# First attention of a two-layer block: Q with K and V with the output projection joined, the loads inside its block, rows in three transfers

## The chip, the cores and the metric

The program runs on one core of a Trainium2 chip. A core has TensorE (matrix products; PE in the profile, PEld for its weight loads), VectorE (DVE), ScalarE (ACT), GpSimd (POOL) and SyncE (SP), which here only issues transfers. The metric is the device time of one execution in microseconds; of each kernel several runs are made and the median counts.

## The reference, cut to what matters

The network has four steps, each with a layer norm ahead and a residual behind: attention, a mixture of 12 experts, a second attention over 4096 fixed keys, a mixture of 8 experts. The change touches only the first, on x of 4 batches by 512 rows by 256 columns, all in fp32:

```
scale = 1.0 / jnp.sqrt(jnp.asarray(x.shape[-1], x.dtype))
Q = jnp.einsum('bsd,de->bse', x, W_q)
K = jnp.einsum('bsd,de->bse', x, W_k)
V = jnp.einsum('bsd,de->bse', x, W_v)
scores = jnp.einsum('bqe,bke->bqk', Q, K) * scale
attn = jax.nn.softmax(scores, axis=-1)
out = jnp.einsum('bqk,bke->bqe', attn, V)
return jnp.einsum('bse,ed->bsd', out, W_o)
```

Here x is the normalized input, there is one head of width 256, and the weights are 256 by 256. The result is added to x. The layer norm of the sum goes to the router of the 12 experts.

## The kernel before

The rows of x lie in SBUF as 16 tiles of 128 rows. A batch is four tiles (`TB`), and a *lane* works on one batch: lane one has banks 0 to 3 of the eight PSUM banks, lane two banks 4 to 7. There are two passes (`it`), each with a pair of batches. A kernel is a sequence of blocks; in a block each engine has its own program, written out by hand, with waits on semaphores between them, and at its end all engines wait for each other.

The first block holds the loads on SyncE (x in two transfers of 8 tiles, `load_x`, with the weights between and behind them) and the constants: identity, index rows and masks on GpSimd, their casts on VectorE. The second block is the attention. In it, for each pass and lane:

- VectorE and GpSimd normalize the rows (`norm_stats`, `norm_pool`, `norm_apply`: xn), TensorE transposes xn against the identity (`norm_tensor`), ScalarE copies the result from PSUM to xnT (`norm_scalar`).
- TensorE computes Q and K transposed (`project`, 4 matmuls of 512 columns each) and V (8 of 256 columns, rows in partitions). ScalarE takes Q to qT with the scale, VectorE takes K to kT and V to v.
- `scores`: 8 matmuls of 512 columns. VectorE takes the negative maximum of each row, ScalarE the exponential and its sum (pm, rsum).
- `turn_probs`: 16 transposes of pm; VectorE and ScalarE copy two tiles each to pT.
- `weigh`: 8 matmuls of 512 columns, with v as the stationary operand, giving the output transposed; ScalarE copies it to oT (the same place as qT).
- `output`: 8 matmuls of 256 columns with Wo. VectorE multiplies with the reciprocal sums and adds to x (`add_result`).
- A second ("late") normalization of the sum, its transposes (`turn_late`), its store to DRAM by SyncE, and the `router` of the experts: 8 matmuls of 12 columns for each lane.

In the second pass the first pass's late transposes and routers stand on TensorE between the projections and the scores. SyncE loads the experts' second weights (w2all), half of them in each pass, the second half behind the stores of the late rows. Behind the attention follows the routing on VectorE, and the experts.

## Time and profile before

| | us |
|---|---|
| median of 3 runs | 2114.28 |
| lowest and highest of them | 2111.88, 2115.38 |
| profiled execution, span from first to last instruction | 2123.9 |
| end of the first block (VectorE's first instruction in the attention) | 12.41 |
| Q of lane one, first pass | 22.27 |
| scores of the first pass | 44.34 |
| end of the last router matmul of the first attention | 164.51 |

The page gives no time for the profiled execution beside its span. TensorE is busy for 92% of the span, VectorE for 74%, ScalarE for 63%. A matmul in fp32 shows as two records on PE, a transpose as one. Rows of a timeline merge equal instructions; the length of a merged row runs to the modelled end of its last instruction, so where rows stand directly behind each other, the difference of their starts is the price of a group. The clock column is the share of the full TensorE clock that was granted; its two levels here are 1.2 and 2.4 GHz. The level ahead of the trace's first record of the clock is not in that column, and is read from how long the matmuls take.

### The profile page before, as it was taken

What the parts mean: (1) busy time and instruction counts of PE and PEld (TensorE: products, weight loads), DVE (VectorE), ACT (ScalarE), POOL (GpSimd) and SP (SyncE); (2) the same over time, 40 slices, a digit from 0 to 9 for tenths busy, and PEclk for the clock granted to TensorE, in tenths of its full rate; (3) what the DMA queues carried; (4) which work ended last, traced back from release to release, by engine and by line L of the source; (5) the groups of instructions that cost most, each with busy time, mean ns of one, the idle gap of its engine ahead of it and who ended that gap; (6) DMA issues with size and microseconds to landing.
All of it is one profiled execution on the core that took longest, in us unless ns stands there. A gap on an engine that the chain in (4) does not pass through costs nothing. (4 is left out here: it accounts for less than half of the span.)

```text
span 2123.9 us, 40427 instructions
## 1 busy us (share of the span) xinstructions
PE 1959.5 (92%) x15916; PEld 987.3 (46%) x15916; DVE 1564.4 (74%) x2062; ACT 1346.4 (63%) x2652; POOL 332.1 (16%) x331
## 2 busy tenths in 40 slices
PE   6993999996669999999999999999999999989986
PEld 3653989994323333333333333333333333446664
DVE  2537112213789999999999999999999999825434
ACT  1220444441037878888888888888888888763222
POOL 0001334431210100000000000000000000002562
PEclk9995999997569999999999999999999999989999
DMA  4201767766540313102222102221112000001224
GB/s 147 94 21 64 231 219 257 259 212 133 132 31 17 58 47 42 20 15 37 30 37 24 20 22 29 30 39 23 20 36 66 10 8 8 17 26 38 72 82 159
DMA packets 168417, 150.45 MB, mean 71 GB/s; under 512 B 89594, under 2 KB 136678, under 8 KB 167462
## 3 DMA queue, kind: packets, MB, share of 16 engines
q1 hardware_dynamic: 158822, 122.16, 24.5%
q0 software_dynamic: 9408, 25.70, 3.8%
q8 instruction: 128, 2.10, 0.4%
q14 instruction: 59, 0.48, 0.1%
HBM read 108.30 MB, written 32.37 MB: 66 GB/s over the span
## 5 line engine op out<-in xcount | busy, mean ns | idle before, releaser
L1102 DVE TENSOR_REDUCE maxp<-banks 128x2 f32<-128x1024 f32 x1024 | 1236.5, 1222 | 29.6 <-PE banks L1096 29.5
L1811 ACT ACTIVATE pring<-banks 128x512 f32<-128x512 f32 x2048 | 1111.2, 597 | 195.2 <-PE banks L1676 74.4
L1691 PE MATMUL banks<-pring,vcur 128*17 128x256 f32 x8192 | 641.3, 387 | 9.0 <-ACT osb L1805 8.1
L1676 PE MATMUL banks<-qst,kst 50*128 50x512 f32 x2048 | 511.0, 496 | 0.0
L1096 PE MATMUL banks<-kst,qst 50*128 50x512 f32 x2048 | 421.1, 409 | 37.8 <-DVE maxp L1102 18.3
L1676 PEld LDWEIGHTS banks<-qst,kst 50*128 50x128 f32 x2048 | 192.1, 184 | 429.3 <-ACT pring L1811 408.1
L1691 PEld LDWEIGHTS banks<-pring,vcur 128*17 128x17 f32 x8192 | 138.9, 95 | 379.6 <-issue 191.9
L822 ACT ACTIVATE hT<-banks,b 128x128 f32<-128x128 f32 x295 | 107.8, 368 | 189.7 <-PE banks L758 174.3
L1096 PEld LDWEIGHTS banks<-kst,qst 50*128 50x128 f32 x2048 | 197.6, 190 | 60.1 <-DVE maxp L1102 38.9
L960 DVE TENSOR_SCALAR yo<-banks,wblock 128x256 f32<-128x256 f32 x59 | 28.5, 484 | 224.9 <-PE banks L767 224.9
L1648 POOL TENSOR_TENSOR osb<-osb,pairs 64x512 f32<-64x512 f32 x31 | 39.5, 1273 | 715.9 <-DMA pairs<-osb 715.9
L758 PE MATMUL banks<-xgT,w1r 128*128 128x128 f32 x1180 | 144.7, 278 | 2.4 <-ACT hT L822 1.4
L758 PEld LDWEIGHTS banks<-xgT,w1r 128*128 128x128 f32 x1180 | 138.8, 194 | 3.7 <-ACT hT L822 2.2
L767 PE MATMUL banks<-w2all,hT 128*128 x590 | 137.8, 381 | 0.0
L767 PEld LDWEIGHTS banks<-w2all,hT 128*128 128x128 f32 x590 | 107.6, 190 | 15.0 <-issue 2.7
L1653 POOL TENSOR_TENSOR osb<-osb,pairs 64x512 f32<-64x512 f32 x31 | 39.6, 1277 | 443.0 <-DMA pairs<-reciprocals 443.0
L711 POOL DMA_INDIRECT expert_rows<-yo,target_i x59 | 61.4, 1041 | 159.5 <-DVE yo L960 154.5
L2154 PE MATMUL banks<-wgu,xgT 128*128 x156 | 54.8, 475 | 7.6 <-DVE hs L2412 4.1
L2402 DVE COPY xgT<-banks 128x256 f32<-128x256 f32 x39 | 16.5, 424 | 44.4 <-PE banks L2167 29.2
L2197 PE MATMUL banks<-wd,hT 88*128 x156 | 41.9, 391 | 5.5 <-DVE hT L2418 5.1
L2072 POOL DMA_INDIRECT expert_rows<-yo,target_i x39 | 38.8, 995 | 37.3 <-ACT yo L2260 30.4
L2247 ACT ACTIVATE sg<-banks 128x176 f32<-128x176 f32 x39 | 12.4, 318 | 47.7 <-PE banks L2154 25.9
(326 smaller groups left out, 1284.8 us busy)
## 6 DMA issues: line engine op xcount, KB each, us to landing
w1r<-in_L_ffn_w SPq DMA_DIRECT2D x59, 640.0 KB
kst<-key_parts SPq DMA_DIRECT2D x18, 512.0 KB
key_parts<-ksp SPq DMA_DIRECT2D x32, 256.0 KB
w2all<-in_L_ffn_w SPq DMA_DIRECT2D x12, 640.0 KB, 7.8
qst<-query_parts SPq DMA_DIRECT2D x90, 64.0 KB
kf<-in_kT SPq DMA_DIRECT2D x16, 256.0 KB
vcur<-in_v SPq DMA_DIRECT2D x16, 256.0 KB, 8.9
yb<-expert_rows SPq DMA_DIRECT2D x8, 512.0 KB, 7.2
```

The source lines that it names most:

```text
L711: nc.gpsimd.indirect_dma_start(placed, bass.IndirectOffsetOnAxis(ap=target_i[:, b:b + 1], axis=0), yo[b % YO][:], None).then_inc(y_out[b % ...
L758: mm = nc.tensor.matmul(ps[:, HB + n % HR, 0:P], w1r[b % W1R][:, k, i * P:(i + 1) * P], xgT[b % 2][:, k, :], start=(k == 0), stop=(k == KD ...
L767: mm = nc.tensor.matmul(ps[:, YB + b % 2, 0:D], hT[b % 2][:, i, :], w2all[:, bass.ds(e, 1), i, :].rearrange("p o d -> p (o d)"), start=(i ...
L822: nc.scalar.activation(hT[b % 2][:, i, :], ps[:, HB + n % HR, 0:P], ACT.Relu, bias=b1[:, bass.ds(e * NI + i, 1)]).then_inc(h_taken, 1)
L1096: mm = nc.tensor.matmul(ps[:, base + r, :], qst[i][rows, hp, qt * P:(qt + 1) * P], keys[rows, hp, kb * 512:(kb + 1) * 512], start=True, st ...
L1102: return nc.vector.tensor_reduce(maxp[:, :, hp, qt, kb], ps[:, base:base + 2, :], X, ALU.max)
L1653: nc.gpsimd.tensor_tensor(osb[0:2 * VR], osb[0:2 * VR], bc[:], ALU.mult).then_inc(out_done, 1)
L1676: nc.tensor.matmul(ps[:, score_bank(n), :], kst[g % 2][rows, h, kt * P:(kt + 1) * P], qst[i][rows, h, :], start=True, stop=True).then_inc( ...
L1691: mm = nc.tensor.matmul(ps[VR * j:VR * j + VC, 7, cols], vcur[g % 2][:, 2 * m + j // 2, 2 * h + j % 2, :], pring[:, (G % 2) * HG + j, cols ...
L1811: nc.scalar.activation(pring[:, n % (2 * HG), :], ps[:, score_bank(n), :], ACT.Exp, scale=float(DH) ** -0.5).then_inc(exp_done, 1)
L2154: mm = nc.tensor.matmul(ps[:, bank, 0:2 * H1], xgT[b % 2][:, k, :], wgu[:, k, bass.ds(experts[b], 1)].rearrange("p o g h -> p (o g h)"), s ...
L2197: mm = nc.tensor.matmul(ps[:, 5 + u % 2, 0:D], hT[u % 2][0:HC, c, :], wd[:, bass.ds(e, 1), c, :].rearrange("p o d -> p (o d)"), start=(c = ...
```

## The change

Three things change, all in the first two blocks of before.

The weights are joined. The scores are (xn Wq)(xn Wk)^T = xn (Wq Wk^T) xn^T, and the result is P (xn Wv) Wo = P (xn (Wv Wo)). So the kernel turns Wq, Wk and Wv with 12 transposes (`turn_weights`), copies them from PSUM, multiplies Wq Wk^T and Wv Wo with 8 matmuls of 256 columns (`join_weights`), and ScalarE takes the products to wqk (with the scale) and wvo. From then on `project` computes T = xn wqk (tT, taken by ScalarE) and v = xn wvo (taken by VectorE); the scores are T against xnT; `weigh` has pT as the stationary operand and v as the moving one, 16 matmuls of 256 columns, and gives the output rows at once. K, kT, oT and `output` are gone.

The first block is gone: its programs stand as `load_inputs`, `set_constants` and `copy_constants` at the head of the attention block's programs, with no wait of all engines between. GpSimd waits for VectorE's constant before it normalizes.

The rows of x come in three transfers, of 4, 4 and 8 tiles, the first ahead of the four weights of 256 by 256, the others behind them.

In before TensorE's program begins as follows (xn is the normalized input, wq, wk and wv the weights, ident the identity, banks the PSUM):

```order
L373 UNCONDITIONAL_BRANCH
L180 MATMUL banks<-ident,xn 128x128 x16
L378 MATMUL banks<-xnT,wq 128x512 x4
L378 MATMUL banks<-xnT,wk 128x512 x4
L394 MATMUL banks<-wv,xnT 128x256 x8
L378 MATMUL banks<-xnT,wq 128x512 x4
L378 MATMUL banks<-xnT,wk 128x512 x4
L394 MATMUL banks<-wv,xnT 128x256 x8
```

In the change it begins with the weights' transposes and the two products, and lane two's transposes stand behind them:

```order
L385 MATMUL banks<-ident,wq 128x128 x4
L385 MATMUL banks<-ident,wk 128x128 x4
L385 MATMUL banks<-ident,wv 128x128 x4
L180 MATMUL banks<-ident,xn 128x128 x8
L395 MATMUL banks<-wkT,wqT 128x256 x4
L401 MATMUL banks<-wo,wvT 128x256 x4
L180 MATMUL banks<-ident,xn 128x128 x8
L414 MATMUL banks<-xnT,wqk 128x512 x4
L421 MATMUL banks<-wvo,xnT 128x256 x8
L414 MATMUL banks<-xnT,wqk 128x512 x4
L421 MATMUL banks<-wvo,xnT 128x256 x8
```

Of three projections for a lane two are left, and 20 small instructions stand ahead of the first of them.

From the scores to the second pass TensorE has in before (pm is the exponentials, pT their transposes, qT holds oT here):

```order
L411 MATMUL banks<-kT,qT 128x512 x16
L419 MATMUL banks<-ident,pm 128x128 x32
L428 MATMUL banks<-pT,v 128x512 x12
L437 MATMUL banks<-wo,qT 128x256 x8
L428 MATMUL banks<-pT,v 128x512 x4
L180 MATMUL banks<-ident,xn 128x128 x8
L437 MATMUL banks<-wo,qT 128x256 x8
L180 MATMUL banks<-ident,xn 128x128 x8
```

and in the change:

```order
L438 MATMUL banks<-xnT,tT 128x512 x16
L446 MATMUL banks<-ident,pm 128x128 x32
L456 MATMUL banks<-v,pT 128x256 x16
L180 MATMUL banks<-ident,xn 128x128 x8
L456 MATMUL banks<-v,pT 128x256 x16
L180 MATMUL banks<-ident,xn 128x128 x8
```

The output's 16 matmuls are gone, the weigh step has twice the matmuls with half the columns, and no lane's work stands inside the other's.

The diff, cut to its core:

```diff
-                tiles = slice(h * NT // 2, (h + 1) * NT // 2)
+                tiles = (slice(0, TB), slice(TB, 2 * TB), slice(2 * TB, NT))[h]
...
+            def load_inputs(sp):
+                load_x(sp, 0)
+                for w, n in ((wq, "L0_attn_W_q"), (wk, "L0_attn_W_k"), (wv, "L0_attn_W_v"), (wo, "L0_attn_W_o")):
+                    sp.dma_start(w[:], a[n].rearrange("(k p) e -> p k e", p=P)).then_inc(qkv_in, 16)
+                load_x(sp, 1)
+                load_x(sp, 2)
+                for w, n in ((wr, "L0_ffn_Wr"), (wp1, "L0_ffn_Wp1"), (wqt, "wqT"), (wot, "woT")):
+                    sp.dma_start(w[:], a[n].rearrange("(k p) e -> p k e", p=P)).then_inc(load_w, 16)
...
+                        load_inputs(sp)
...
+                        set_constants(pool)
+                        pool.wait_ge(setup_done, 4)
...
-                        def project(L, w, bank, done):
+                        def turn_weights():
+
+                            pe.wait_ge(setup_done, 2)
+                            for n, w in enumerate((wq, wk, wv)):
+                                pe.wait_ge(qkv_in, 16 * 4)
+                                for m in range(KD):
+                                    for k in range(KD):
+                                        mm = nc.tensor.transpose(ps[:, WEIGHT_BANKS[n], m * D + k * P:m * D + (k + 1) * P],
+                                                                 w[:, k, m * P:(m + 1) * P], ident[:])
+                                mm.then_inc(w_turned, 1)
+
+                        def join_weights():
+
+                            pe.wait_ge(wT_act, 1)
+                            pe.wait_ge(wT_dve, 1)
+                            for k in range(KD):
+                                for m in range(KD):
+                                    mm = nc.tensor.matmul(ps[:, 7, k * D:(k + 1) * D], wqT[:, m, k * P:(k + 1) * P], wkT[:, m, :],
+                                                          start=(m == 0), stop=(m == KD - 1))
+                            mm.then_inc(wqk_mm, 1)
+                            pe.wait_ge(wT_act, 2)
+                            for k in range(KD):
+                                for m in range(KD):
+                                    mm = nc.tensor.matmul(ps[:, 6, k * D:(k + 1) * D], wvT[:, m, k * P:(k + 1) * P], wo[:, m, :],
+                                                          start=(m == 0), stop=(m == KD - 1))
+                            mm.then_inc(wvo_mm, 1)
+
+                        def project(L, it):
+                            B = L.bank
+                            pe.wait_ge(L.taken, KD * (it + 1))
+                            if it:
+                                pe.wait_ge(L.x_done, TB * it)
+                            else:
+                                pe.wait_ge(wqk_taken, 1)
                             for m in range(KD):
                                 for k in range(KD):
-                                    mm = nc.tensor.matmul(ps[:, bank + m, :], w[:, k, m * P:(m + 1) * P], L.xnT[:, k, :],
+                                    mm = nc.tensor.matmul(ps[:, B + 2 + m, :], wqk[:, k, m * P:(m + 1) * P], L.xnT[:, k, :],
                                                           start=(k == 0), stop=(k == KD - 1))
-                                mm.then_inc(done, 1)
-
-                        def qkv(L, it):
-                            B = L.bank
-                            pe.wait_ge(L.taken, KD * (it + 1))
-                            pe.wait_ge(qkv_in, 16 * 3)
-                            if it:
-                                pe.wait_ge(L.x_done, TB * it)
-                            project(L, wq, B + 2, L.q_mm)
-                            project(L, wk, B, L.k_mm)
+                                mm.then_inc(L.t_mm, 1)
+                            if it == 0:
+                                pe.wait_ge(wvo_taken, 1)
                             for i in range(TB):
-                                if i % 2 == 0:
-                                    pe.wait_ge(L.q_taken, KD * it + i // 2 + 1)
                                 for k in range(KD):
-                                    mm = nc.tensor.matmul(ps[:, B + 2 + i // 2, (i % 2) * D:(i % 2 + 1) * D],
-                                                          L.xnT[:, k, i * P:(i + 1) * P], wv[:, k, :],
+                                    mm = nc.tensor.matmul(ps[:, B + i // 2, (i % 2) * D:(i % 2 + 1) * D],
+                                                          L.xnT[:, k, i * P:(i + 1) * P], wvo[:, k, :],
                                                           start=(k == 0), stop=(k == KD - 1))
                                 if i % 2:
                                     mm.then_inc(L.v_mm, 1)
 
                         def scores(L, it):
 
-                            pe.wait_ge(L.k_taken, KD * (it + 1))
+                            pe.wait_ge(L.t_taken, KD * (it + 1))
                             if it:
                                 pe.wait_ge(L.late.taken, KD * it)
                             for i in range(TB):
-                                if i >= 2:
-                                    pe.wait_ge(L.v_taken, 2 * it + i - 1)
+                                if i < 2:
+                                    pe.wait_ge(L.v_taken, 2 * it + i + 1)
                                 if i == 2 and it:
                                     pe.wait_ge(L.z_done, it)
                                 for m in range(KD):
-                                    mm = nc.tensor.matmul(ps[:, L.bank + i, :], L.qT[:, m, i * P:(i + 1) * P], L.kT[:, m, :],
+                                    mm = nc.tensor.matmul(ps[:, L.bank + i, :], L.tT[:, m, i * P:(i + 1) * P], L.xnT[:, m, :],
                                                           start=(m == 0), stop=(m == KD - 1))
...
-                        def weigh(L, it, m):
+                        def weigh(L, it):
 
                             pe.wait_ge(L.pT_dve, 2 * (it + 1))
                             pe.wait_ge(L.pT_act, 2 * (it + 1))
-                            for kb in range(TB):
-                                mm = nc.tensor.matmul(ps[:, L.bank + m, :], L.v[:, kb, m * P:(m + 1) * P], L.pT[:, kb, :],
-                                                      start=(kb == 0), stop=(kb == TB - 1))
-                            mm.then_inc(L.pv_mm, 1)
-
-                        def output(L, it):
-                            pe.wait_ge(L.o_taken, KD * (it + 1))
-                            pe.wait_ge(load_w, 16 * WEIGHTS)
                             for i in range(TB):
-                                for m in range(KD):
+                                for kb in range(TB):
                                     mm = nc.tensor.matmul(ps[:, L.bank + 2 + i // 2, (i % 2) * D:(i % 2 + 1) * D],
-                                                          L.oT[:, m, i * P:(i + 1) * P], wo[:, m, :],
-                                                          start=(m == 0), stop=(m == KD - 1))
+                                                          L.pT[:, kb, i * P:(i + 1) * P], L.v[:, kb, :],
+                                                          start=(kb == 0), stop=(kb == TB - 1))
                                 if i % 2:
-                                    mm.then_inc(L.proj_mm, 1)
+                                    mm.then_inc(L.pv_mm, 1)
 
                         def turn_late(L, it):
                             if it + 1 < PAIRS_OF_BATCHES:
-                                pe.wait_ge(L.k_taken, KD * (it + 2))
+                                pe.wait_ge(L.v_taken, 2 * (it + 2))
...
+                        turn_weights()
                         norm_tensor(pe, 0, one)
+                        join_weights()
                         norm_tensor(pe, 0, two)
                         for it in range(PAIRS_OF_BATCHES):
-                            qkv(one, it)
-                            qkv(two, it)
+                            project(one, it)
+                            project(two, it)
...
-                            weigh(one, it, 0)
-                            weigh(one, it, 1)
-                            weigh(two, it, 0)
-                            output(one, it)
-                            weigh(two, it, 1)
+                            weigh(one, it)
                             if it + 1 < PAIRS_OF_BATCHES:
                                 norm_tensor(pe, it + 1, one)
-                            output(two, it)
+                            weigh(two, it)
...
+                        act.wait_ge(w_turned, 1)
+                        nc.scalar.copy(wqT[:].rearrange("p k d -> p (k d)"), ps[:, WEIGHT_BANKS[0], :]).then_inc(wT_act, 1)
+                        act.wait_ge(w_turned, 3)
+                        nc.scalar.copy(wvT[:].rearrange("p k d -> p (k d)"), ps[:, WEIGHT_BANKS[2], :]).then_inc(wT_act, 1)
                         for it in range(PAIRS_OF_BATCHES):
-                            for L in lanes:
+                            for c, L in enumerate(lanes):
                                 if it:
-                                    act.wait_ge(L.v_mm, 2 * it)
+                                    act.wait_ge(L.score_mm, TB * it)
                                 norm_scalar(act, it, L)
+                                if it == 0 and c == 0:
+                                    act.wait_ge(wqk_mm, 1)
+                                    nc.scalar.activation(wqk[:].rearrange("p k d -> p (k d)"), ps[:, 7, :], ACT.Copy,
+                                                         scale=scale).then_inc(wqk_taken, 1)
+                                    act.wait_ge(wvo_mm, 1)
+                                    nc.scalar.copy(wvo[:].rearrange("p k d -> p (k d)"), ps[:, 6, :]).then_inc(wvo_taken, 1)
                             for L in lanes:
                                 for m in range(KD):
-                                    act.wait_ge(L.q_mm, KD * it + m + 1)
-                                    if it:
-                                        act.wait_ge(L.proj_mm, 2 * it)
-                                    nc.scalar.activation(L.qT[:, m, :], ps[:, L.bank + 2 + m, :], ACT.Copy,
-                                                         scale=scale).then_inc(L.q_taken, 1)
+                                    act.wait_ge(L.t_mm, KD * it + m + 1)
+                                    nc.scalar.copy(L.tT[:, m, :], ps[:, L.bank + 2 + m, :]).then_inc(L.t_taken, 1)
...
-                            for L in lanes:
-                                for m in range(KD):
-                                    act.wait_ge(L.pv_mm, KD * it + m + 1)
-                                    nc.scalar.copy(L.oT[:, m, :], ps[:, L.bank + m, :]).then_inc(L.o_taken, 1)
...
+                        copy_constants(dve)
                         dve.wait_ge(x_loaded[0], 16)
-                        for c, L in enumerate(lanes):
-                            norm_vector(dve, 0, rows_of(0, c), L)
+                        norm_vector(dve, 0, rows_of(0, 0), lanes[0])
+                        dve.wait_ge(w_turned, 2)
+                        nc.vector.tensor_copy(wkT[:].rearrange("p k d -> p (k d)"), ps[:, WEIGHT_BANKS[1], :]).then_inc(wT_dve, 1)
+                        dve.wait_ge(x_loaded[1], 16)
+                        norm_vector(dve, 0, rows_of(0, 1), lanes[1])
                         for it in range(PAIRS_OF_BATCHES):
                             for L in lanes:
-                                for m in range(KD):
-                                    dve.wait_ge(L.k_mm, KD * it + m + 1)
-                                    nc.vector.tensor_copy(L.kT[:, m, :], ps[:, L.bank + m, :]).then_inc(L.k_taken, 1)
                                 for j in range(2):
                                     dve.wait_ge(L.v_mm, 2 * it + j + 1)
-                                    nc.vector.tensor_copy(L.v[:, 2 * j:2 * j + 2, :], ps[:, L.bank + 2 + j, :]).then_inc(L.v_taken, 1)
+                                    nc.vector.tensor_copy(L.v[:, 2 * j:2 * j + 2, :], ps[:, L.bank + j, :]).then_inc(L.v_taken, 1)
```

## Rows read from the trace of the kernel before

**Rows 1.** The profile's page, its first line.

```profile
span 2123.9 us, 40427 instructions
```

**Rows 2.** Windows by stage: stretch, its length, each engine's busy time, clock, DMA share, GB/s.

```profile
0.00:165.00 165.00, 141.32 (x512) 88.35 (x512) 62.94 (x175) 36.00 (x73) 10.10 (x23) 0.96 0.27 84
165.00:640.00 475.00, 380.82 (x2428) 312.13 (x2428) 201.08 (x402) 148.47 (x374) 142.54 (x139) 0.83 0.61 172
640.00:1900.00 1260.00, 1251.00 (x12118) 453.45 (x12116) 1203.90 (x1191) 1099.78 (x2039) 87.95 (x70) 1.00 0.17 29
```

**Rows 3.** Timeline, 0 to 40 us: start, length, engine, line, operation, [idle before <-releaser].

```profile
0.81 0.46 SPq L267 DMA_DIRECT2D x<-in_x  x1
...
2.45 0.63 SPq L275 DMA_DIRECT2D wv<-in_L_attn_W_v  x1
...
3.64 2.22 SPq L278 DMA_DIRECT2D wo<-in_L_attn_W_o  x1
...
11.54 0.43 SPq L284 DMA_DIRECT2D bp<-in_L_ffn_bp  x1
...
12.41 1.41 DVE L149 BATCH_NORM_STATS2 stats<-x 128x6 f32<-128x256 f32 x4 [9.71 <-PEq L270]
...
15.60 1.38 DVE L161 TENSOR_SCALAR xn<-x,meanvar,rstd 128x256 f32<-128x256 f32 x4 [1.17 <-POOL rstd L170]
...
16.07 1.97 PE L180 MATMUL banks<-ident,xn 128*128 128x128 f32 x8 [16.07 <-DVE xn L161]
...
20.51 1.57 PEld L180 LDWEIGHTS banks<-ident,xn 128*128 128x128 f32 x8 [2.87 <-DVE xn L161]
...
22.27 5.02 PE L378 MATMUL banks<-xnT,wq 128*128 128x512 f32 x8
...
27.13 3.60 PE L378 MATMUL banks<-xnT,wk 128*128 128x512 f32 x8
```

**Rows 4.** DMA issues of the first 30 us: count, size, median us to landing.

```profile
wv<-in_L_attn_W_v SPq DMA_DIRECT2D x1, 256.0 KB, 6.1
```

**Rows 5.** Line 267, the two loads of x: issue to landing.

```profile
DMA to landing us min/median/max: 5.6/7.0/8.5
```

**Rows 6.** Timeline of TensorE, 40 to 100 us.

```profile
40.89 3.62 PE L394 MATMUL banks<-wv,xnT 128*128 128x256 f32 x16
44.34 13.90 PE L411 MATMUL banks<-kT,qT 128*128 128x512 f32 x32
58.07 3.73 PE L419 MATMUL banks<-ident,pm 128*128 128x128 f32 x32
...
71.94 3.62 PE L437 MATMUL banks<-wo,qT 128*128 128x256 f32 x16
...
83.22 1.04 PE L180 MATMUL banks<-ident,xn 128*128 128x128 f32 x8
84.09 3.60 PE L378 MATMUL banks<-xnT,wq 128*128 128x512 f32 x8
```

**Rows 7.** Timeline of TensorE, 100 to 200 us.

```profile
106.94 3.81 PE L454 MATMUL banks<-wr,pm 128*128 128x12 f32 x32 [0.29 <-ACT pm L175]
110.60 15.61 PE L411 MATMUL banks<-kT,qT 128*128 128x512 f32 x32
126.04 3.72 PE L419 MATMUL banks<-ident,pm 128*128 128x128 f32 x32
...
147.63 3.72 PE L437 MATMUL banks<-wo,qT 128*128 128x256 f32 x16 [0.68 <-ACT qT L521]
...
155.91 1.97 PE L180 MATMUL banks<-ident,pm 128*128 128x128 f32 x8 [3.69 <-DVE pm L161]
157.67 6.84 PE L454 MATMUL banks<-wr,pm 128*128 128x12 f32 x32
```

**Rows 8.** Timeline of VectorE, 40 to 100 us.

```profile
69.64 1.38 DVE L161 TENSOR_SCALAR xn<-x,meanvar,rstd 128x256 f32<-128x256 f32 x4 [1.12 <-POOL rstd L170]
...
75.59 0.88 DVE L541 SCALAR_TENSOR_TENSOR x<-banks,rrec,x 128x256 f32<-128x256 f32 x2 [0.78 <-PE banks L437]
```

More of the change, by code:

```diff
@@ L83, in build @@
         wqt = sb("wqt", [P, KD, D])
-        x_loaded = [sem(f"x_loaded{h}") for h in range(2)]
+        x_loaded = [sem(f"x_loaded{h}") for h in range(3)]
         setup_done, qkv_in, load_w = sem("setup_done"), sem("qkv_in"), sem("load_w")
@@ L261, in build @@
             wq, wk, wv, wo = (sb(n, [P, KD, D], F32, early) for n in ("wq", "wk", "wv", "wo"))
[L262 removed]
+            wqT, wkT, wvT, wqk, wvo = (sb(n, [P, KD, D], F32, early) for n in ("wqT", "wkT", "wvT", "wqk", "wvo"))
+            WEIGHTS = 10
             def load_x(sp, h):
[L266 removed]
+                tiles = (slice(0, TB), slice(TB, 2 * TB), slice(2 * TB, NT))[h]
                 sp.dma_start(x[:, tiles, :], a["x"].rearrange("(t p) d -> p t d", p=P)[:, tiles, :]).then_inc(x_loaded[h], 16)
[L270 to L314 removed]
@@ L580, in _ @@
                             take_logits0(c, PAIRS_OF_BATCHES - 1)
-                attn1_used = [s for L in lanes for s in L.norm_sems + L.late.norm_sems + L.attn_sems]
+                attn1_used = [s for L in lanes for s in L.norm_sems + L.late.norm_sems + L.attn_sems] + weight_sems
             early.close()
```

100 lines of the change are left out of this document (45 added, 55 removed).

## The prediction

> **What bounds the kernel now.** I read the page first, for where the span lies, then the windows by stage, then the order of time of each engine in the first 165 us, the only stretch that the change touches. The reader is to see in the windows that TensorE is busy 141 of the first 165 us [rows 2], and in the timelines that from 22.27 us on it runs from one matmul straight into the next until its last router: each row starts where the row ahead of it leaves off, and the idle times are fractions of a microsecond, 0.68 us the largest before the tail of the stage [rows 3, 6, 7]. So first attention is bound by the count of TensorE passes, and what is taken from there comes off the time. The chain of waits on the page tells only of the last stage. Ahead of 22.27 us nothing but loading and normalizing happens: VectorE has its constants done and then stands idle for 9.71 us, until 12.41 us [rows 3], although the first rows of x land at 0.81 + 5.6 = 6.4 us [rows 3, 5]. What holds it is the end of the first block, which waits for SyncE to have issued its last small load (11.54 + 0.43 us) [rows 3].
>
> An fp32 matmul shows as two records. At the full clock one of 512 columns takes 13.73 us / 16 = 0.858 us (scores, from 44.34 to 58.07), one of 256 columns 3.45 us / 8 = 0.431 us (V, from 40.89 to 44.34) [rows 6]. Half the columns, half the time.
>
> **Passes removed.** For each of four batches, K goes: 4 matmuls of 512 columns, 3.43 us (the row of 27.13 us, 3.60 with its drain) [rows 3]. The output projection goes: 8 of 256 columns, 3.45 us [rows 6]. T takes Q's place and V' = xn (Wv Wo) takes V's, shape for shape. Weighing changes from 8 matmuls of 512 columns (6.86 us) to 16 of 256 (6.90 us). So 4 x (3.43 + 3.45 - 0.04) = 27.4 us. With the output projection its wait for ScalarE's copies of oT goes, idle for 0.68 us once [rows 7]. Sum in the steady part: 28.1 us.
>
> The weigh step now loads a stationary 128x128 tile for every 256 columns, where it loaded one for every 512. V and the output projection have just that shape, and their 16 records take 3.62 us with the drain, 0.216 us each [rows 6], with no idle time ahead of a matmul: the loads are hidden there, and I cost them at nothing. The Trainium skill (TensorE: Matmul & The Clock Gate, Part 3, "What overlaps and what doesn't") says that a weight load runs beside a matmul in flight only when it goes to another row group; all these tiles use all rows. By that rule no load would be hidden in the new weigh step; the case is a rival below.
>
> **The start.** SyncE, GpSimd and VectorE do their loads and constants inside the attention block. The first x transfer is 4 tiles, half as long; weights are 0.7 us for 256 KB (wv lands at 2.45 + 6.1 = 8.55 us, the three weights between it and x at 6.4 us take 2.1) [rows 3 to 5]. So x lands at about 6.4 - 1.4 = 5.0 us, and the four weights, which PE waits for together, at 5.0 + 4 x 0.7 = 7.8 us, the second x at 9.2 us. In before SyncE stood 2.22 us on wo [rows 3], behind 2.75 MB of transfers; now wo follows after 1.25 MB, and in before the second x went out after 1.75 MB without a stall, so I count none. Then, step by step:
> - VectorE starts lane one at 5.0 us; from its first statistics to the first transpose it takes 16.07 - 12.41 = 3.66 us, to the whole of xn 4.6 us [rows 3]: xn is there at 9.6 us, before TensorE wants it.
> - TensorE turns wq, wk, wv from 7.9 us: 12 transposes by 1.57 / 8 = 0.196 us at the low clock, 1.2 GHz [rows 3], to 10.2 us; then xn of lane one, 8 transposes, to 11.8 us.
> - The copies of the turned weights (0.6 to 0.7 us each) end at 9.8 (wqT), 10.7 (wkT) and 11.2 us (wvT), ahead of 11.8 us: hidden by the transposes. Without that cover they would cost one copy, 0.7 us. Behind VectorE's new wait for the turned wk stands lane two's normalization: 10.7 + 4.6 = 15.3 us, needed at 17.0.
> - Joining: Wq Wk^T is 4 matmuls of 256 columns at the low clock, twice 0.431, so 3.45 us, to 15.25 us. In before Q's four matmuls took 4.86 us up to K's instead of 3.43 [rows 3]: after the transposes the clock was still low, and it rose to 2.4 GHz within them. I take the same here, a rise near the end of the first product, so Wv Wo runs at the full clock: 1.72 us, to 17.0 us.
> - Lane two's transposes, 0.87 us, to 17.85 us. ScalarE takes wqk by 15.9 and wvo by 17.8 us; behind those two waits on ScalarE stand lane two's xnT copies (to 19.2 us), needed at 24.7. All are hidden; the added copies would else cost 0.6 us each.
> - T and V' of both lanes, 4 x 3.44 = 13.8 us, to 31.6 us, where the scores start. In before they start at 44.34 us [rows 6]: 12.7 us earlier. Two K projections, 6.9 us, are in the 28.1 already; the start alone gives 5.9 us, net of the joining.
>
> **Sum.** 28.1 + 5.9 = 34.0 us. After the stage everything starts relative to its end, and the code is the same. The profiled execution's span is 2123.9 us [rows 1], 9.6 us above the median of the runs, 2114.28, and the page shows nothing around it; 34.0 us is so small a share that a difference or a ratio gives the same to 0.2 us. 2123.9 - 34.0 = 2089.9 us for a span, and 2114.28 - 34.0 = **2080.3 us** for the time.
>
> **What comes late next.** TensorE has work all through, so side engines matter where they pass it. VectorE ends the next pair's normalization at 71.02 us, 12.95 us after the scores [rows 6, 8]; now at 45.3 + 13 = 58.3 us; adding lane one's result (2 x 0.88 us) [rows 8] ends at 60 us, T of the next pair wants it at 64.3 us. The late norms follow, 4.6 us each as at the start, with lane two's result between: to 70.9 us, and only then VectorE copies V' of lane one (four copies, 2.8 us, the last bound by V' itself at 78.2 us). TensorE waits for them ahead of the late transposes, about 0.2 us. The second half of w2all follows the late rows on SyncE's queue and moves with them.
>
> **Bounds of what the trace does not show.** (a) The clock at the start: low to the end of the joining and into T as into Q before costs 1.72 + 0.7 + 1.43 = 3.8 us more; high already at 7.9 us gives 1.73 + 20 x (0.196 - 0.109) = 3.5 us back (0.109 from the 0.87 us of 8 transposes, 83.22 to 84.09 [rows 6]). (b) The weights' landing: a stall on wo again, 2.2 us late; without wo's own 0.7 us, that much early. (c) The routers: 32 records take 3.81 us at the high clock and 6.84 at the low one [rows 7], and the scores after the first router took 15.4 us (110.60 to 126.04) instead of 13.73: if the shorter stage keeps the clock, the tail gives 3.0 + 0.9 and the middle 1.7 us. I take them unchanged: the routers and the gaps ahead of them are the same instructions.
>
> **The rivals.**
> - Low clock through the joining (a): 34.0 - 3.8 = 30.2, so 2084.1 us. For it: the transposes of before did not raise the clock; against: in before it rose within the first projection, and the joining is as long. 0.10.
> - The loads come late (b): 2082.5 us. 0.06.
> - The clock stays up in a router stretch: 3.9 more, 2076.4 us. For it: the low clock there began only after TensorE had idled 3.69 us ahead of the last transposes, a close thing; against: the gap stays. 0.09.
> - Weight loads not hidden in weighing: 128 records by the 0.196 us of a weight load [rows 3] = 25.1 us, 2105.4 us; by the page's rule above this is what would come. The rows of V, where they are hidden, speak against it. 0.02.
> - The work is cut but the path is not: if VectorE and ScalarE set the pace of this stage, only the start's 5.9 us come, 2108.4 us. Against: 141 busy of 165 us. 0.02.
> - Slower: the mixture stage from 165 to 640 us runs at a mean clock of 0.83 with TensorE busy 381 of 475 us [rows 2]. It swings between the two levels, and how it does so may hang on when it starts. Work by clock there is 475 x 0.83 = 394; from a mean of 394 / 509 = 0.775 on, the stretch is 34 us longer and the gain is gone; at 0.76 it is 44 us longer: 2124 us. Nothing in the rows shows such a swing, and the runs of before lie within 3.5 us. 0.02.
>
> The forecast itself has 0.69. Its own range is 2077 to 2084 us (runs' scatter, 1 us on the landing, half of (a)). For 8 in 10 I take in the two neighbours on either side and the runs' scatter: **2072 to 2087 us**. Below 0.2% (4.2 us) no change can be told from none in this kernel. Faster by more: 0.97, within: 0.01, slower: 0.02.
>
> **What would show it.** Right: first transposes of weights near 8 us, T of lane one from 17.9 us, scores from 31.6 us, the second pair's T near 64 us, the last router's end near 130 us instead of 164.5; weigh rows of 32 records in 6.9 us; the stretch behind as long as before. Wrong: TensorE idle between the weight transposes and the joining, records of 0.4 us in weighing, T of the second pair waiting for VectorE's additions, or a later stage that is longer.

## The result, and the profile after

The changed kernel took 2073.16 us in the median of its first 4 runs (2067.43 to 2076.55), against 2113.52 us of before; the ratio is 0.982 (0.9801 to 0.984). With more runs of both beside each other it was 2072.03 against 2109.67 us, ratio 0.9826 (0.981 to 0.9842), which is 33 to 40 us less; one run of before, of 4129.93 us, is far from all others and left out. The forecast was 2080.3 us, 34.0 us less.

The profiled execution of after: its page's first two lines, then windows by stage, cut where the stages now begin, to set beside [rows 1, 2].

```profile
span 2068.8 us, 40386 instructions
...
PE 1925.2 (93%) x15912; PEld 979.8 (47%) x15912; DVE 1558.7 (75%) x2055; ACT 1343.4 (65%) x2648; POOL 331.4 (16%) x331
```

```profile
0.00:130.00 130.00, 116.62 (x508) 85.67 (x508) 57.52 (x168) 33.55 (x69) 10.08 (x23) 0.96 0.34 107
130.00:605.00 475.00, 378.84 (x2406) 310.96 (x2408) 198.93 (x400) 146.57 (x370) 142.40 (x139) 0.83 0.62 172
605.00:1865.00 1260.00, 1250.97 (x12120) 453.14 (x12116) 1205.71 (x1193) 1099.42 (x2039) 87.96 (x70) 1.00 0.17 29
```

The first attention fits into 130 us where it took 165. The next two windows are cut to the lengths of before's, and hold TensorE's busy times to 1%: 379 us against 381, 1251 against 1251, clock 0.83 and 1.00 again. The stage ends with its last logits (VectorE's last addition to z), first in before, then in after:

```profile
164.55 0.21 DVE L532 TENSOR_TENSOR z<-banks,br 128x48 f32<-128x48 f32 x1 [3.21 <-PE banks L454]
```

```profile
129.62 0.21 DVE L553 TENSOR_TENSOR z<-banks,br 128x48 f32<-128x48 f32 x1 [3.21 <-PE banks L474]
```

That is 34.9 us. From there to the first gate product of the last mixture it is 1812.4 and 1808.9 us in two traces of before, 1810.9 and 1812.3 us in two of the change. So the gain of the traces, up to the last mixture, lies in the first stage.

The start of after, a timeline as in [rows 3]:

```profile
2.89 0.47 SPq L274 DMA_DIRECT2D wo<-in_L_attn_W_o  x1
...
4.59 1.41 DVE L149 BATCH_NORM_STATS2 stats<-x 128x6 f32<-128x256 f32 x4 [1.88 <-DMA x<-in_x]
...
9.11 1.09 PE L385 MATMUL banks<-ident,wq 128*128 128x128 f32 x4 [9.11 <-DMA wo<-in_L_attn_W_o]
...
11.70 1.54 PE L180 MATMUL banks<-ident,xn 128*128 128x128 f32 x8
...
13.07 1.89 PE L395 MATMUL banks<-wkT,wqT 128*128 128x256 f32 x8
...
14.80 1.89 PE L401 MATMUL banks<-wo,wvT 128*128 128x256 f32 x8
...
16.53 1.04 PE L180 MATMUL banks<-ident,xn 128*128 128x128 f32 x8
...
17.40 3.60 PE L414 MATMUL banks<-xnT,wqk 128*128 128x512 f32 x8
```

VectorE begins at 4.59 us with the landing of the first x (12.41 before), TensorE at 9.11 us with the landing of wo, and T of lane one at 17.40 us stands where Q stood at 22.27. The 8 transposes of lane one take 1.54 us with the drain, between the 1.97 of the low clock and the 1.04 of the high one, and the two joining products 1.89 us each: the clock rose while the transposes ran. In the second trace of the change TensorE begins at 8.74 us, these transposes take 1.88 us, so the clock rose near their end, and T stands at 17.38 us.

The rest of TensorE's stage, to set beside [rows 6, 7]:

```profile
31.18 13.90 PE L438 MATMUL banks<-xnT,tT 128*128 128x512 f32 x32
...
48.47 7.07 PE L456 MATMUL banks<-v,pT 128*128 128x256 f32 x32
55.38 1.04 PE L180 MATMUL banks<-ident,xn 128*128 128x128 f32 x8
...
64.04 3.60 PE L414 MATMUL banks<-xnT,wqk 128*128 128x512 f32 x8
...
80.01 3.74 PE L474 MATMUL banks<-wr,pm 128*128 128x12 f32 x32 [0.16 <-ACT pm L175]
83.61 15.68 PE L438 MATMUL banks<-xnT,tT 128*128 128x512 f32 x32
...
121.22 1.73 PE L180 MATMUL banks<-ident,pm 128*128 128x128 f32 x8 [3.69 <-DVE pm L161]
122.74 6.84 PE L474 MATMUL banks<-wr,pm 128*128 128x12 f32 x32
```

Scores start 13.2 us earlier than before (31.18 against 44.34). Weighing is 32 records in 6.91 us (48.47 to 55.38), 0.216 us each, with no idle time. The routers cost what they did: 3.60 us in the middle (80.01 to 83.61; 3.66 in before), 6.84 us at the low clock at the end, after the same idle 3.69 us.

### The profile page after: what moved, and what is told of

It is laid out like the page before. It is cut to its first block and busy times, and to the rows that moved or that the text cites. A ratio compares the mean times of both kernels' runs of the same rounds, so it can differ in the third digit from the quotient of the medians.

```text
span 2068.8 us, 40386 instructions
## 1 busy us (share of the span) xinstructions
PE 1925.2 (93%) x15912; PEld 979.8 (47%) x15912; DVE 1558.7 (75%) x2055; ACT 1343.4 (65%) x2648; POOL 331.4 (16%) x331
## 5 line engine op out<-in xcount | busy, mean ns | idle before, releaser
L1123 DVE TENSOR_REDUCE maxp<-banks 128x2 f32<-128x1024 f32 x1024 | 1236.7, 1221 | 34.9 <-PE banks L1117 34.7
L2423 DVE COPY xgT<-banks 128x256 f32<-128x256 f32 x39 | 16.6, 425 | 37.9 <-PE banks L2188 37.9
L175 ACT COPY xnT<-banks 128x512 f32<-128x512 f32 x12 | 6.4, 589 | 55.1 <-PE banks L180 55.1
L2093 POOL DMA_INDIRECT expert_rows<-yo,target_i x39 | 38.5, 987 | 19.7 <-ACT yo L2281 11.4
```

Source lines behind the costliest of these rows:

```text
L1123: return nc.vector.tensor_reduce(maxp[:, :, hp, qt, kb], ps[:, base:base + 2, :], X, ALU.max)
```

## The experiments

The theory: the time comes off by TensorE's passes, plus what the start gains; what is beyond 34.9 us in the times is scatter of later stages. The rivals: something later got faster too; the start comes from the short first transfer; side engines set part of the path.

### Both kernels once more

The kernels are unchanged. The span of before in the trace that the prediction used is 55 us above that of after, 20 us more than the first attention explains. The gate products of the last mixture, one line of each kernel (count, ns of one, first and last start):

```profile
L2154 PE MATMUL banks<-wgu,xgT x156: 459/459/951, 1977.0 to 2091.5; 128*128 x156
```

```profile
L2175 PE MATMUL banks<-wgu,xgT x156: 459/459/462, 1940.5 to 2037.0; 128*128 x156
```

The same 156 records run over 114.5 us in before and over 96.5 in after.

> The kernel before, once more, for a second trace. In the first trace of it the last mixture's block loop (first gate product to first final addition) took 128.4 us, in that of the change 110.3 us, with the same instructions; the first attention alone accounts for 34.9 us of the medians' 40.4. Theory A: the block loop varies from one execution to the next in every kernel, so this trace shows it at another length, anywhere from 107 to 130 us, while the first attention ends at 164.5 us again and the attention over the fixed keys keeps its length within 1 us. Theory B: the change makes the last mixture faster, through something that stays behind (when it starts, where buffers lie): then this trace shows 128 us again, within 2 us, and its time stays at 2112 to 2115 us.

> The changed kernel, once more, for a second trace and more times. Both theories: first attention ends at 129.6 us, within 0.3 us. Theory A: the last mixture's block loop at any length from 107 to 130 us, and times that scatter over 2067 to 2085 us as that length does. Theory B: 110 us again, within 2 us, and times at 2067 to 2077 us.

The second trace of before:

```profile
L2154 PE MATMUL banks<-wgu,xgT x156: 459/459/462, 1974.1 to 2070.6; 128*128 x156
```

It is 96.5 us, as in after. With the additions behind it, the block loop is 110.3 us here (2084.4 - 1974.1), and 110.3 to 110.6 us in every other trace of this study, whichever kernel; only the first trace of before has 128.4. There the loop has stretches in which two engines start late together:

```profile
1995.93 0.37 ACT L2260 COPY yo<-banks 128x256 f32<-128x256 f32 x1 [2.41 <-remote]
1995.98 0.42 DVE L2418 COPY hT<-banks 88x256 f32<-88x256 f32 x1 [1.95 <-remote]
```

Those two copies waited 2.41 and 1.95 us for something that the trace gives no releaser for. So the 18 us belong to that one execution: theory B falls. Theory A holds only in part, since the loop did not vary again. The times of before do: 2104 to 2117 us over these runs; the three that the forecast started from (2112 to 2115) lie in the upper half. The first attention ended at 165.2 and 129.5 us in these traces; that of before 0.7 us later than in its first one, as its first four Q matmuls took 5.5 us there (22.28 to 27.82) instead of 4.9.

### The start alone

```diff
-            with nc.Block() as block:
-                @block.sync
-                def _(sp):
-                    load_x(sp, 0)
...
+            def load_inputs(sp):
+                load_x(sp, 0)
+                for w, n in ((wq, "L0_attn_W_q"), (wk, "L0_attn_W_k"), (wv, "L0_attn_W_v")):
+                    sp.dma_start(w[:], a[n].rearrange("(k p) e -> p k e", p=P)).then_inc(qkv_in, 16)
+                load_x(sp, 1)
+                load_x(sp, 2)
...
+                        load_inputs(sp)
...
+                        set_constants(pool)
+                        pool.wait_ge(setup_done, 4)
...
+                        copy_constants(dve)
```

> The attention of before with its Q, K, V and output projections, but loads and constants inside its block and x in three transfers. By counting passes: xn of lane one at 9.2 us, of lane two at 13.8 us, Q from 14.3 us, scores from 36.4 us instead of 44.3, all else moved by the same: 7.9 us less, first attention ends at 156.9 us. Rival (the loads set the start: the weights come late, behind x): Q not before 16 us, 6 us less or under. Time by the first: 2105.6 us, plus what the last mixture scatters.

Measured: ratio 0.9975 (0.9961 to 0.9989), 2104.0 us; last logits at 159.0 us, 5.6 us earlier than in the first trace of before. Its rows of VectorE's second normalization, of lane two's transposes and of Q:

```profile
11.20 1.41 DVE L149 BATCH_NORM_STATS2 stats<-x 128x6 f32<-128x256 f32 x4 [2.02 <-DMA x<-in_x]
...
14.82 1.97 PE L180 MATMUL banks<-ident,xn 128*128 128x128 f32 x8 [4.52 <-DVE xn L161]
...
16.58 5.13 PE L378 MATMUL banks<-xnT,wq 128*128 128x512 f32 x8
```

VectorE idles 2.02 us for lane two's x, which lands at 11.2 us, and Q starts at 16.58 us, not at 14.3. The gain is the rival's (under 6 us), but not by its mechanism: it is x that lands late, behind the weights, not the weights.

### The start with lane two's rows ahead

```diff
                 load_x(sp, 0)
+                load_x(sp, 1)
                 for w, n in ((wq, "L0_attn_W_q"), (wk, "L0_attn_W_k"), (wv, "L0_attn_W_v")):
...
-                load_x(sp, 1)
                 load_x(sp, 2)
```

> The attention of before with loads and constants in its block and x in three transfers, as in the earlier run of the start alone, but the second x transfer stands ahead of the three weights. There VectorE waited for lane two's x until 11.2 us and Q began at 16.58 us. If that landing is what held the start: lane two's x is there before lane one's normalization ends (9.2 us), Q from 14.4 us, first attention ends at 156.8 us instead of 159.0. Rival (the weights, now later, hold Q instead): Q at 16 us or later, end not before 158.5 us.

```profile
9.02 1.40 DVE L149 BATCH_NORM_STATS2 stats<-x 128x6 f32<-128x256 f32 x4
...
12.63 1.97 PE L180 MATMUL banks<-ident,xn 128*128 128x128 f32 x8 [2.41 <-DVE xn L161]
...
14.39 5.27 PE L378 MATMUL banks<-xnT,wq 128*128 128x512 f32 x8
```

VectorE goes from lane one to lane two at 9.02 us without a wait, Q starts at 14.39 us, the last logits at 156.9 us: 7.6 us before the first trace of before, as the count gave (7.9). Ratio 0.9955 (0.994 to 0.9971). So the start alone was held by lane two's rows.

### The joined weights alone

```diff
+            with nc.Block() as block:
+                @block.sync
+                def _(sp):
+                    load_inputs(sp)
...
-                        load_inputs(sp)
...
-                tiles = (slice(0, TB), slice(TB, 2 * TB), slice(2 * TB, NT))[h]
+                tiles = slice(h * NT // 2, (h + 1) * NT // 2)
```

> The joined weights, but with loads and constants in a first block that all engines wait for, and x in two transfers. By counting passes: weights turned from 12.4 to 14.8 us, lane one's transposes to 17.4, joining to 22.5 (first product at the low clock), lane two's transposes to 23.4, scores from 37.2 us instead of 44.3, and 21.8 us less behind that as in the change: 28.9 us less, first attention ends at 135.7 us. Rival (the joining runs at the low clock throughout and the first projection too): 25.1 us less. Time by the first: 2084.6 us, plus what the last mixture scatters.

Ratio 0.9875 (0.9854 to 0.9897), 2080.09 us; last logits at 137.7 us, 26.9 us earlier. Between the two numbers expected; TensorE's rows of the start:

```profile
14.59 1.06 PE L394 MATMUL banks<-ident,wv 128*128 128x128 f32 x4
16.37 1.97 PE L180 MATMUL banks<-ident,xn 128*128 128x128 f32 x8 [0.71 <-DVE xn L161]
18.13 3.31 PE L404 MATMUL banks<-wkT,wqT 128*128 128x256 f32 x8
21.27 1.89 PE L410 MATMUL banks<-wo,wvT 128*128 128x256 f32 x8
23.00 1.04 PE L180 MATMUL banks<-ident,xn 128*128 128x128 f32 x8
23.87 3.60 PE L423 MATMUL banks<-xnT,wqk 128*128 128x512 f32 x8
```

Here the transposes stand apart (idle 0.71 us ahead of 16.37), and the first joining product takes 3.14 us up to the second, nearly at the low clock, as the forecast had it for the change itself. T comes at 23.87, half a microsecond late, and the clock fell earlier in the middle routers: 4.54 us instead of 3.74, with 16.4 us for the scores behind them instead of 15.5.

### Only the scores' weights joined

```diff
-                            for n, w in enumerate((wq, wk, wv)):
+                            for n, w in enumerate((wq, wk)):
...
-                                                          L.xnT[:, k, i * P:(i + 1) * P], wvo[:, k, :],
+                                                          L.xnT[:, k, i * P:(i + 1) * P], wv[:, k, :],
...
-                            weigh(one, it)
+                            weigh(one, it, 0)
+                            weigh(one, it, 1)
+                            weigh(two, it, 0)
+                            output(one, it)
+                            weigh(two, it, 1)
```

> The change with only Wq Wk^T joined: 8 weight transposes and 4 joining matmuls, V, weighing and the output projection as before. By counting passes: T of lane one at 16.5 us, scores from 30.3 us, the output projections back (4 x 3.45 us and one wait of 0.7 us), first attention ends at 143.6 us, 14 us later than in the change. Rival (a side engine sets part of the path, and the join of the output side frees ScalarE of its copies): more than 16 us later.

Ratio 0.99 (0.9886 to 0.9915); last logits at 142.5 us, 12.9 us later than in the change.

```profile
7.93 1.09 PE L386 MATMUL banks<-ident,wq 128*128 128x128 f32 x4 [7.93 <-DMA wo<-in_L_attn_W_o]
...
11.02 1.89 PE L396 MATMUL banks<-wkT,wqT 128*128 128x256 f32 x8
14.13 1.41 PE L180 MATMUL banks<-ident,xn 128*128 128x128 f32 x8 [1.21 <-DVE xn L161]
15.37 3.60 PE L409 MATMUL banks<-xnT,wqk 128*128 128x512 f32 x8
```

The weights landed at 7.9 us in this execution, the order of loads being the change's, and after the joining TensorE idles 1.21 us for lane two's xn. T is at 15.37 us, 1.1 us earlier than counted. From T to the end it is 127.1 us against 112.2 in the change: 14.9 us for the output side. Counted: 4 x (3.45 - 0.04) + 0.68 = 14.3 us. Of the rest 0.2 us are the last transposes (1.76 us to the routers against 1.52), 0.2 the gap ahead of the last output, 0.84 us from row to row where 0.68 were counted, and 0.2 two output groups that take 3.53 and 3.56 us. The rival (over 16 us) falls.

### Two transfers of x in the change

```diff
-                tiles = (slice(0, TB), slice(TB, 2 * TB), slice(2 * TB, NT))[h]
+                tiles = slice(h * NT // 2, (h + 1) * NT // 2)
```

> The change with x in two transfers of 8 tiles, the first ahead of the weights. If the weights' landing and the joining set the start: weights at 9.6 us instead of 9.0, T of lane one at 18.0 us instead of 17.4, first attention ends at 130.2 us. Rival (the short first transfer is what buys the early start, since it lets the normalization begin 2 us earlier): T at 19.4 us, end at 131.6 us or later.

```profile
9.57 1.09 PE L384 MATMUL banks<-ident,wq 128*128 128x128 f32 x4 [9.57 <-DMA wo<-in_L_attn_W_o]
...
12.15 1.26 PE L180 MATMUL banks<-ident,xn 128*128 128x128 f32 x8
...
17.57 3.60 PE L413 MATMUL banks<-xnT,wqk 128*128 128x512 f32 x8
```

T at 17.57 us against 17.40, last logits at 129.9 us against 129.6; ratio 0.9829 (0.9816 to 0.9843). The rival (T at 19.4 us) falls: the weights (9.57 us) set the start, not the first rows. The 0.2 to 0.3 us cannot be credited to the third transfer: with three transfers T started at 17.40 and 17.38 us in the two traces of the change and at 17.92 us in the tail's trace below, whose start is the same code.

### A wait for each weight

```diff
-                                pe.wait_ge(qkv_in, 16 * 4)
+                                pe.wait_ge(w_in[n], 16)
...
+                            pe.wait_ge(w_in[3], 16)      (ahead of Wv Wo)
```

> The change, but TensorE waits for each of the four weights by itself, where it waits for all four before the first transpose (9.1 us). If the common wait costs: first transposes at 5.3 us, the joining from 10 us, then lane two's xn (x of lane two lands at 10.4 us) is last: T of lane one at 15.5 us instead of 17.4, first attention ends at 127.7 us. Rival (the clock then stays low through the joining, as the transposes stand apart): T at 17.4 us, no gain.

```profile
5.43 1.09 PE L386 MATMUL banks<-ident,wq 128*128 128x128 f32 x4 [5.43 <-DMA wq<-in_L_attn_W_q]
7.79 1.12 PE L386 MATMUL banks<-ident,wk 128*128 128x128 f32 x4 [1.28 <-DMA wk<-in_L_attn_W_k]
...
11.26 1.89 PE L396 MATMUL banks<-wkT,wqT 128*128 128x256 f32 x8
...
14.71 1.22 PE L181 MATMUL banks<-ident,xn 128*128 128x128 f32 x8
15.77 3.60 PE L416 MATMUL banks<-xnT,wqk 128*128 128x512 f32 x8
```

The first transposes start at 5.43 us, the joining at 11.26 us, at the high clock, although the transposes stand 1.28 us apart; T at 15.77 us, last logits at 127.9 us, 1.7 us earlier than in the change. wk landed at 7.8 us here, which is why the joining came 1.3 us later than expected. The time (2071.21 us, ratio 0.9822, 0.9801 to 0.9843) cannot tell this from the change; the trace can.

### Matmuls in the tail's idle stretch

```diff
-                        for L in lanes:
-                            turn_late(L, PAIRS_OF_BATCHES - 1)
+                        turn_late(one, PAIRS_OF_BATCHES - 1)
+                        for i in range(4):
+                            nc.tensor.matmul(ps[:, one.bank + 3, :], wvo[:, 0, 0:P], one.xnT[:, 0, :], start=True, stop=True)
+                        turn_late(two, PAIRS_OF_BATCHES - 1)
```

> The change with four more matmuls (128 columns, into a bank that nobody reads) in the idle stretch of 3.69 us ahead of the last late transposes. If the idle stretch lowers the clock: the last 8 transposes and the 32 router records run at 2.4 GHz, 1.04 and 3.8 us instead of 1.73 and 6.84, first attention ends at 125.9 us instead of 129.6. Rival (four short matmuls, 0.9 us, do not keep the clock, or the routers' 12 columns lower it themselves, as in the middle of the stage): end at 128 us or later, no gain beyond 1.6 us.

The four matmuls move 512 columns each, not 128 as that text says, and fill 3.60 us:

```profile
116.19 3.60 PE L504 MATMUL banks<-xnT,wvo 128*128 128x512 f32 x8
120.04 1.41 PE L180 MATMUL banks<-ident,pm 128*128 128x128 f32 x8 [0.26 <-DVE pm L161]
121.29 5.34 PE L474 MATMUL banks<-wr,pm 128*128 128x12 f32 x32
```

The idle stretch shrinks to 0.26 us, and the routers take 5.34 us instead of 6.84: the clock falls in their middle (granted 1.00 from 121 to 122 us, 0.50 from 123 us on; in the change 0.50 from 122 us, while the last transposes ran). Last logits at 126.7 us, 2.9 us earlier; ratio 0.9811 (0.9798 to 0.9825).

Not all of the 2.9 us is the tail's. The same trace has, earlier in the stage:

```profile
17.92 3.60 PE L414 MATMUL banks<-xnT,wqk 128*128 128x512 f32 x8
...
84.12 13.98 PE L438 MATMUL banks<-xnT,tT 128*128 128x512 f32 x32
```

T starts 0.5 us later than in the change, and the scores of the second pair take 13.8 us up to the next row instead of 15.5: behind the middle routers the clock stayed up in this execution (granted 1.00 from 80 to 89 us), with instructions that are the change's up to there. Why is open. The tail itself, from the first of its transposes to the last logits, takes 11.4 us (115.31 to 126.67) instead of 13.1 (116.50 to 129.62): 1.8 us of the 3.7 expected, close to the 1.6 that the rival allowed. So its mechanism is the one seen: with the idle stretch filled, the clock still falls within the routers, only later.

### Both

```diff
+                                pe.wait_ge(w_in[n], 16)                          (as above)
+                            nc.tensor.matmul(ps[:, one.bank + 3, :], ...)        (four, as above)
```

> The change with a wait of its own for each weight and with the four matmuls of 512 columns in the idle stretch of the tail. If both act by themselves: first attention ends at 129.6 - 1.7 - 2.9 = 125.0 us, within 0.7 us; time 4.6 us below the change's. Rival (the clock in the tail hangs on when the stage began, so the tail's part comes and goes): end between 125 and 128 us.

```profile
118.10 1.41 PE L181 MATMUL banks<-ident,pm 128*128 128x128 f32 x8 [0.26 <-DVE pm L162]
119.34 4.64 PE L476 MATMUL banks<-wr,pm 128*128 128x12 f32 x32
```

Last logits at 124.0 us: 5.6 us before the change, and below the range expected (124.3 to 125.7), so the sum of the two earlier gains was not what came. T starts at 14.28 us, 3.1 us before the change's, as the weights landed earlier here than in the run before (TensorE begins on wk at 6.55 us instead of 7.79). The tail takes 10.7 us (113.37 to 124.02), 2.5 us less than in the change; its routers took 4.64 us, so its part does differ between executions, though the end that the rival gave (125 to 128 us) did not come either. The time is 2067.97 us against 2111.91 of before, ratio 0.9785 (0.9769 to 0.98), below the change's interval (0.981 to 0.9842), each taken beside its own runs of before.

| kernel | last logits at, us | earlier than before's first trace | ratio |
|---|---|---|---|
| before, two traces | 164.6, 165.2 | | 1 |
| start alone | 159.0 | 5.6 | 0.9975 |
| start, lane two's rows ahead | 156.9 | 7.6 | 0.9955 |
| only the scores' weights | 142.5 | 22.1 | 0.99 |
| joined weights alone | 137.7 | 26.9 | 0.9875 |
| two transfers | 129.9 | 34.7 | 0.9829 |
| the change, two traces | 129.6, 129.5 | 34.9, 35.1 | 0.9826 |
| a wait for each weight | 127.9 | 36.6 | 0.9822 |
| matmuls in the tail | 126.7 | 37.9 | 0.9811 |
| both | 124.0 | 40.5 | 0.9785 |

The ratios follow the stage through all rows: taken from 2110 us they lie within 2.1 us of the stage's gain (the change: 36.7 us against 34.9, its interval 33 to 40), 4.9 us above it in the last row. Except in that row, each interval holds the stage's gain: so far as the times can tell nothing later took or gave. The last row's interval (42 to 49 us) lies above its 40.5 us, and its trace does not show where the rest went: from the last logits to the first gate product of the last mixture it has 1815.5 us, where the twelve traces have 1809 to 1819.

## Why the prediction was right or wrong

**What bounds the stage: held.** The steady part, from the scores of the first pair to the last logits, was counted at 28.1 us less with its two K projections ahead of the scores, 21.2 without; it measured 98.4 us (31.18 to 129.62) against 120.2 (44.34 to 164.55): 21.8 us. The second pair's T came at 64.04 us (64.3 counted). The output side alone measured 14.9 us, 14.3 counted. VectorE's chain came within a microsecond of its count too, the late norms ending at 70.1 us (70.9), and TensorE's wait of 0.2 us ahead of the late transposes did not come.

**Weight loads hidden: held.** 0.216 us a record in weighing, as in V. By the Trainium skill's rule (TensorE: Matmul & The Clock Gate, Part 3, "What overlaps and what doesn't") each load would have stood ahead of its matmul, some 6 us a batch more by the forecast's estimate; the trace, with 0.216 us a record, does not agree.

**The loads: wrong by 1.2 us in the profiled execution.** x landed at 4.5 us (5.0 forecast), but wo at 2.89 + 6.1 = 9.0 us, not at 7.8. I took 0.7 us for each 256 KB from three transfers behind a long one. With the same order of loads and the common wait, TensorE began at 7.93, 8.74, 9.11 and 9.18 us in four traces, and with a first x twice as long at 9.57 us: the 7.8 us forecast are the early end of what these loads do. SyncE did not stand on wo, as forecast; it stood 3.09 us on wr, behind everything that mattered.

**The clock at the start: wrong by 1.7 us, the other way.** I had the first joining product at the low clock and only the second at the high one. The row of the transposes shows the clock rising within them; both products ran at 0.216 us a record. What I had read from before (transposes leave the clock low) came from transposes in two groups with 2.47 us idle between them; the joined weights alone, with their transposes apart by 0.71 us, came near to what I expected, and the run with a wait for each weight did not, with 1.28 us apart. In the tail's trace, with the change's start unaltered, the first product took 1.85 us and T came at 17.92 us. What tells these apart is left open.

**The sum: 34.0 forecast, 34.9 measured in the stage.** The two wrong steps cancel to 0.5 us at T (17.40 against 17.85); that is luck. The start, net of the joining, came to 6.3 us against 5.9 (scores 13.2 us earlier, less two K projections). Alone, start and joined weights give 5.6 and 26.9 us, 2.5 less than together: 0.8 of it ahead of the first projection and 1.7 behind, where the middle routers and the scores after them ran longer at the low clock in the joined weights alone (20.8 us against 19.1).

**The time: 2080.3 against 2073.16 us.** Of the 7.1 us, 0.9 are the stage's. Before's median over more runs is 2109.67, 4.6 us below the one I subtracted from. The rest, 1.6 us, is less than the runs of one kernel scatter. So the term of the sum that was most off is the base: three runs within 3.5 us of each other, where the runs of before lie from 2104 to 2117 us. With it the time came out below the forecast's own 2077 to 2084 us and near the lower end of 2072 to 2087.

**The rivals.** Low clock through the joining, weight loads not hidden, a stage set by side engines, and a slower mixture did not come: 0.83 was granted there again. Late loads came, at 1.2 of the 2.2 us. The clock did not stay up in the routers, though the time lies nearer to that rival's 2076.4 us than to the forecast: the routers took 3.60 and 6.84 us, the scores behind the first 15.5 us, as in before. That the fall in the tail can be put off by filling the idle stretch, the two runs with matmuls there show; in one of them the clock also stayed up in the middle of the stage.

## What to carry to other kernels

Where an engine runs without a gap, count its passes at the measured price of one (here 0.216 us a record of 256 columns): the counts of this rewrite came within 4% of what its parts measured. Joining two weight matrices costs its own matmuls once and saves in every batch: alone, with nothing of the loads moved, T started 1.6 us later than Q did (23.87 against 22.27), and the stage was still 26.9 us shorter. Ask of each transfer at the start who waits for it: waiting for each weight by itself brought T 1.6 us forward in one trace and 3.1 in another, while splitting the rows gave nothing that stands out from the scatter of the landings. Before a gain is put down to the place that was changed, compare the stretches ahead of it too: of 2.9 us in the tail's trace, 1.7 came from a place that nobody had touched. Take the base from many runs and a second trace, as one trace may hold stalls of its own.

## What the runs showed of the hardware

- After nothing but transposes of fp32 tiles TensorE's clock rose from 1.2 to 2.4 GHz in the profiled execution of the change (1.54 us for the 8 of lane one, 0.216 us a record right after); with the same start it rose only within the first product in the tail's trace (1.70 us for the 8, then 1.85 for a product of 1.73 at the high clock).
- The granted clock fell with TensorE busy throughout, during or right behind the middle routers of 12 columns, in eleven of twelve traces (in the change 1.00 until 84 us, 0.50 from 85 us); in one it stayed at 1.00 with the same instructions. Behind the tail's filling matmuls it fell within the routers (1.00 until 122 us, 0.50 from 123 us).
- Loads in the same order landed up to 1.4 us apart in different executions (wo at 7.8 to 9.2 us in six traces).
- One trace of twelve held some 18 us of short stalls in the last mixture, on several engines together, with no releaser in the trace; what they were stays open.
